# An attention and expert layer on eight cores: the first root on ScalarE and VectorE, and the first pair's projections in another order

### Which function is being tuned?

```python
def layer(x):                       # x: (16, 512, 128) float32
    x = x + attn(layernorm(x))      # 16 heads of 64, softmax over 512 keys, biases on q, k, v and output
    x = x + ffn(layernorm(x))       # 2 shared experts and 16 routed ones, the 4 best by softmax(x @ router_w.T)
    return x

def layernorm(x, eps=1e-5):
    m, v = x.mean(-1, keepdims=True), x.var(-1, keepdims=True)
    return (x - m) / jnp.sqrt(v + eps)

def attn(y):
    q, k, v = y @ Wq.T + bq, y @ Wk.T + bk, y @ Wv.T + bv      # split into heads
    att = softmax(q @ k.T / 8, axis=-1)
    return (att @ v) @ Wo.T + bo
```

### Which lines change?

The first root is taken by ScalarE (square root) and VectorE (reciprocal) in place of GpSimd's power; the norm of the first two tiles comes ahead of the first weights' split on ScalarE; one warming product less. The loads of the biases and the router weights move from ScalarE's queue to SyncE's, behind the first two groups of weights and behind the sixth. The values' tiles 2 and 3 are projected at step 1 of the first pair, into `ps_z`, in which the maxima's products of that pair stood; the second pair's maxima tile 1 goes to `ps_o`. The third pair's keys and queries move from steps 14 and 15 to 8 and 9, and ScalarE's evictions of them with them. Five products with zeros, added to the score banks while they are open, stand at step 1.

```diff
-WARM = 20
+WARM = 19
-PE_FIRST = dict(proj_k=14, proj_q=15, proj_v=None)
-ACT_FIRST = dict(k_in=12, q_hi=15, w_hi=9, v_hi=None)
+PE_FIRST = dict(proj_k=8, proj_q=9, proj_v=None)
+ACT_FIRST = dict(k_in=8, q_hi=12, w_hi=15, v_hi=None)
-PE_FIRST_V = {8: 2, 9: 3}
-ACT_FIRST_V = 8
-DVE_FIRST_V = {1: (0, 1), 5: (2, 3)}
+PE_FIRST_FILL = (2, 3)
+ACT_FIRST_V = 4
+DVE_FIRST_V = {1: (0, 1), 3: (2, 3)}
...
         def max_banks(x, t):
-            return (ps_z, ps_s, ps_o, ps_z)[t] if x == 0 else ps_o if x == 1 and t == 0 else ps_z
+            return (ps_z, ps_s, ps_o, ps_z)[t] if x == 0 else ps_o if x == 1 and t < 2 else ps_z
...
         def v_bank(g, kc):
-            return ps_m[:, kc % 2 if g == 0 else 1, :]
+            if g == 0:
+                return (ps_m if kc < 2 else ps_z)[:, kc % 2, :]
+            return ps_m[:, 1, :]
...
-            for k in range(EARLY + 2):
+            load_w(0)
+            load_w(1)
+            sp.dma_start(b_col[:, :], b_cols).then_inc(S["b_in"], 16)
+            for k in range(2, EARLY + 2):
                 load_w(k)
+            sp.dma_start(rw32[:, :], rwT).then_inc(S["rw_in"], 16)
...
-            rstd_of(0)
-
-            pool.wait_ge(S["rstd_ok"], 1)
...
-            act.dma_start(b_col[:, :], b_cols).then_inc(S["b_in"], 16)
-            act.dma_start(rw32[:, :], rwT).then_inc(S["rw_in"], 16)
...
+            def first_root():
+                act.wait_ge(S["var_ok"], 1)
+                act.activation(ln[:, 2, :], ln[:, 1, :], ACT.Sqrt).then_inc(S["root_ok"], 1)
...
+            first_root()
+            first_norm()
             weights_hi(0)
-            first_norm()
             xT_hi(0)
             weights_hi(1)
...
             weights_hi(2)
+            act.wait_ge(S["pinit"], 1)
+            v_hi(0, 0)
+            v_hi(0, 1)
             weights_hi(3)
...
-            act.wait_ge(S["pinit"], 1)
-            v_hi(0, 0)
-            v_hi(0, 1)
...
             def ln_shift(n):
+                if n == 0:
+                    dve.wait_ge(S["root_ok"], 1)
+                    nc.vector.reciprocal(ln[:, 2, :], ln[:, 2, :]).then_inc(S["rstd_ok"], 1)
...
                 if kc == 0:
-                    if x > 0:
-                        pe.wait_ge(S["o_ok"], x)
+                    pe.wait_ge(*((S["o_ok"], x) if x > 0 else (S["max_ok"], NB + 2)))
...
+            def add_zeros(n):
+                for i in range(n):
+                    mm(ps_s[:, i % 2, :], warm[:, 0:P], warm[:, :], start=False, stop=False, skip_group_check=True)
...
-                        pe.wait_ge(S["max_ok"], 3 if n == 1 and t == 0 else n * NB + t)
+                        if n == 1 and t == 0:
+                            add_zeros(PE_FIRST_FILL[0])
+                            pe.wait_ge(S["max_ok"], 3)
+                        elif n == 1 and t == 2:
+                            pe.wait_ge(S["vlo_ok"], 4)
+                        else:
+                            pe.wait_ge(S["max_ok"], n * NB + t)
                         queries_scores(n, t)
+                    if x == 0 and at == 1:
+                        add_zeros(PE_FIRST_FILL[1])
                     if at == 1:
                         less_maxima(x)
-                    if x == 0 and at in PE_FIRST_V:
-                        pe.wait_ge(S["vlo_ok"], PE_FIRST_V[at] - 1)
-                        project_v(0, PE_FIRST_V[at])
+                    if x == 0 and at == 1:
+                        project_v(0, 2)
+                        project_v(0, 3)
...
                         if x == 0:
-                            pe.wait_ge(S["vlo_ok"], 3)
+                            pe.wait_ge(S["vlo_ok"], 1)
...
-                        pe.wait_ge(*((S["vlo_ok"], 4) if x == 0 else (S["kstep_ok"], x + 3)))
+                        pe.wait_ge(*((S["vlo_ok"], 2) if x == 0 else (S["kstep_ok"], x + 3)))
```

More of the change, by code:

```diff
@@ L158, in preln_layer @@
         names = """ident selz gate_zero w_hi_ok w_lo_ok w_lo_pool warm_ok b_in rw_in rw_ok bv_ok b_turned b_out_ok
-            pinit var_ok ln_chain rstd_ok shift_ok xn_first xn_dve xn_ok xT xT_hi_ok xT_lo_ok x1T_in
+            pinit var_ok ln_chain root_ok rstd_ok shift_ok xn_first xn_dve xn_ok xT xT_hi_ok xT_lo_ok x1T_in
             proj k_in kstep_ok klo_ok qhi_ok qlo_ok vproj vhi_ok vlo_ok smax max_ok neg_ok first_q
```

### Where does the old version spend its time?

The page is one execution under the profiler, slowest core; times in us unless marked ns, Lnnn a source line. Parts: engine busy times, 40 slices in busy tenths (PEclk is TensorE's granted clock), DMA queues, the critical chain, the costliest instruction groups (busy, mean ns, idle before and its releaser), DMA issues.

```text
span 230.4 us, 6426 instructions; the slowest of 8 cores (228.3 to 230.5 us)
## 1 busy us (share of the span) xinstructions
PE 217.7 (94%) x2656; PEld 121.5 (53%) x2656; DVE 182.7 (79%) x301; ACT 136.9 (59%) x247; POOL 176.0 (76%) x176
## 2 busy tenths in 40 slices
PE   7888999999999999999999989999998999999993
PEld 2322466555656566566555555556555557444430
DVE  3496799997999797978979998888898736587464
ACT  2665866758775677576646564956464457538430
POOL 1399889897979798889899987877778964375551
PEclk9997999999999999999999999999999999999999
DMA  6891000000000000000000000000000000000011
GB/s 133 254 305 63 3 3 1 6 0 3 3 0 3 3 3 0 3 1 3 3 0 3 3 1 3 0 3 3 1 3 3 0 3 3 0 0 4 1 46 46
DMA packets 4109, 5.28 MB, mean 23 GB/s; under 512 B 624, under 2 KB 2288, under 8 KB 4080
## 3 DMA queue, kind: packets, MB, share of 16 engines
q1 hardware_dynamic: 3520, 4.72, 7.0%
q10 hardware_dynamic: 560, 0.15, 0.3%
HBM read 4.35 MB, written 0.52 MB: 21 GB/s over the span
## 4 chain that ended last, share of the span: by engine, by line
PE 63%; DVE 23%; issue 6%; ACT 5%; POOL 1%; POOLq 0%; DVEq 0%; ACTq 0%
PE ps_s L861 14%; DVE mx L577 8%; PE ps_o L853 5%; PE ps_o L854 5%; PE ps_o L855 5%; PE ps_z L826 4%; PE ps_m L786 4%; PE ps_m L790 3%; PE ps_m L787 3%; PE ps_s L869 3%; DVE o_sb L588 3%; PE ps_o L939 3%; PE ps_m L891 3%; ACT p L429 3%; DVE q_lo L565 2%
## 5 line engine op out<-in xcount | busy, mean ns | idle before, releaser
L313 POOL TENSOR_TENSOR p_lo<-p 128x512 bf16<-128x512 f32 x126 | 133.3, 1081 | 26.7 <-ACT p L429 26.7
L429 ACT ACTIVATE p<-ps_s 128x512 f32<-128x512 f32 x128 | 69.7, 594 | 57.6 <-PE ps_s L861 30.4
L577 DVE TENSOR_REDUCE mx<-ps_z 128x2 bf16<-128x1024 f32 x61 | 74.5, 1221 | 8.3 <-PE ps_z L826 8.1
L853 PE MATMUL ps_o<-vt,p 128*128 128x65 bf16 x512 | 56.2, 193 | 0.6 <-DVE o_sb L588 0.4
L853 PEld LDWEIGHTS ps_o<-vt,p 128*128 128x128 bf16 x512 | 47.6, 97 | 16.3 <-issue 5.2
L854 PE MATMUL ps_o<-vt,p 128*128 128x64 bf16 x512 | 56.2, 195 | 0.0
L855 PE MATMUL ps_o<-vt,p_lo 128*128 128x65 bf16 x512 | 55.8, 192 | 0.0
L854 PEld LDWEIGHTS ps_o<-vt,p 128*128 128x128 bf16 x512 | 47.7, 97 | 5.6
L855 PEld LDWEIGHTS ps_o<-vt,p_lo 128*128 128x128 bf16 x512 | 47.8, 99 | 0.0
L861 PE MATMUL ps_s<-q_hi,kt 64*128 64x512 bf16 x128 | 25.2, 391 | 2.5 <-ACT p L429 1.7
L861 PE MATMUL ps_s<-q_lo,kt 64*128 64x512 bf16 x128 | 24.6, 380 | 0.0
(11 more groups left out here) (158 smaller groups left out, 374.5 us busy)
## 6 DMA issues: line engine op xcount, KB each, us to landing
w<-w SPq DMA_DIRECT2D x12, 256.0 KB, 8.5
x1T<-yT SPq DMA_DIRECT2D x1, 512.0 KB, 9.8
outT<-o_st SPq DMA_DIRECT2D x4, 128.0 KB, 1.9
y_tok<-y SPq DMA_DIRECT2D x1, 256.0 KB, 10.0
y_tok<-y SPq DMA_DIRECT2D x1, 128.0 KB, 2.7
y_tok<-y ACTq DMA_DIRECT2D x1, 128.0 KB, 3.3
w<-w SPq DMA_DIRECT2D x1, 128.0 KB, 8.3
b_col<-b_cols ACTq DMA_DIRECT2D x1, 12.5 KB, 4.5
```

The lines of the kernel that those rows point to most:

```text
L313: nc.gpsimd.tensor_tensor(p_lo[:, h, kc, :], p32[:, h, kc, :], p_hi(h, kc), ALU.subtract).then_inc(S["plo_ok"], 1)
L429: act.activation(p32[:, h, kc, :], ps_s[:, s % 2, :], ACT.Exp, scale=SCALE).then_inc(S["exp_ok"], 1)
L577: nc.vector.tensor_reduce(mx[:, x % 2, :, t], max_banks(x, t)[:, :, :], AX.X, ALU.max).then_inc(S["max_ok"], 1)
L853: mm(d, ph, vh, start=(kc == 0 and t == 0), stop=False, skip_group_check=True)
```

### How long did it take before?

| | |
|---|---|
| time, median of 3 runs | 232.39 us (231.91 to 232.68) |
| time of the profiled execution | 232.27 us |
| its span, slowest core | 230.4 us (all cores 228.3 to 230.5) |
| PE busy | 217.7 us (94%) |
| DVE busy | 182.7 us (79%) |
| POOL busy | 176.0 us (76%) |
| ACT busy | 136.9 us (59%) |
| chain that ended last | PE 63%, DVE 23%, issue 6%, ACT 5% |

### What happened to the run time?

Faster: a run takes 0.82% less time than it did.

| | before | after |
|---|---|---|
| time, median | 232.16 us (231.91 to 232.68, 4 runs) | 230.40 us (230.24 to 230.43, 4 runs) |
| ratio, 95% interval | | 0.9918 [0.9903, 0.9934] |
| span of the slowest core | 230.5 us | 228.6 us |
| spans of all cores | 228.3 to 230.5 us | 227.9 to 228.6 us |
| PE busy / DVE busy / POOL busy / ACT busy | 217.7 / 182.7 / 176.0 / 136.9 us | 217.2 / 183.2 / 174.8 / 138.5 us |

The change made the kernel 1.76 us faster. Two executions (257.80 and 259.04 us, one of the kernel before and one of a variant) ran slow, with all cores of one die at a mean clock of 0.82 to 0.88, and are left out of every ratio.

What follows compares the result with a forecast made beforehand. The change acts on the first 26 us, behind which TensorE (94% busy) fills the kernel; 0.2 us at the start and 1.3 us from the moved products sum to 1.5 us, 232.4 to 230.9 us, range 229.5 to 232.4.

Steps and rivals of the forecast that it cites:

- The start: Ahead of the first maxima: only the dropped zero product is given back, loads perhaps a little earlier; 0.2 us together.
- The products off the chain: Values' tiles 2 and 3, 2.67 us from 20.22 us at clock 0.50, move into a gap: 1.3 us, clock included.
- the reading of one core as the kernel: At 20.22 to 22.89 us: the chain's 2.67 us at a clock granted at 0.50 counted as the kernel's.
- what takes the gain back: After the move: ScalarE's values' evictions before the third exponential and VectorE's rests before the next maxima take back about half.
- The way to a slower end: Clock stays at 0.50 longer, over third pair's projections; values' rests delay maxima: about 1 us lost, 233.4 us; slower 0.11.

### Why was the prediction right, and where its reasons were off?

**Main cause.** The kernel before lost TensorE's clock at about 19 us on some of its cores in every execution, and its time is that of the slowest core. In its profiled execution four of eight cores were granted 0.50 (1.2 GHz) between about 19 and 22 us, on core 1 after two stretches in which PE was busy for 1.02 of 2 and 1.08 of 2 us. That core needed 19.93 us from the first row maximum of the first pair to the tenth maximum, a stretch that takes 18.35 us at 1.00 (2.4 GHz). Each of 26 executions of that kernel (the profiled one and the 25 that the experiments were compared with) had one to six such cores, seen by a mean clock of 0.992 or 0.993 and a span of about 230 us in place of 229. Five products with zeros at the first pair's first step, and nothing else, took the time from 232.16 to 231.09 us: 1.07 us of the 1.76. This was shown by an experiment that could only add work. The rest is the new order of the projections: 0.24 us up to the tenth maximum and 0.37 us behind it, 1.68 us together; the 0.08 us that are left are about what the start is worth.

The Trainium skill, "TensorE: Matmul & The Clock Gate", Part 1, says that the throttled state is the default and that activity releases it, and that the moment of release varies from run to run. The traces agree with the two states: 0.50 and 1.00 are the two levels of the granted clock here, and values between them stand only for windows in which it changed. What varied in these traces was whether it fell at all: the same program kept its clock on four cores and lost it on four. No wait in this stretch was long: TensorE's idle time ahead of one product was 0.95 us at most, on cores that lost the clock and on cores that kept it.

**The start: 0.2 us expected, 0.1 to 0.3 measured in the changed kernel, with a reason that holds on some cores only.** The argument was that the faster root of the first norm is hidden behind the zero products, which run on until about 8 us, so that only the one product that is dropped counts. Putting the old start back into the changed kernel cost 0.09 us, and 0.29 us without the zeros. The root did reach the normed rows sooner, 0.57 us from the variance to the first of them on VectorE where it had been 1.23 us, and on the slowest core of the changed kernel the transposes of the normed rows on TensorE still began when the zero products ended, at about 8.3 us. Alone, in the kernel whose clock falls, the start was worth 0.54 us (interval of the ratio 0.9968 to 0.9987), which the prediction would not have given: in the kernel before, the zero products ended anywhere between 7.02 and 8.61 us, and on five of the eight cores ScalarE's last normed rows came after them, by up to 1.2 us. There the root was not hidden.

**The products off the chain: 1.3 us expected with the clock, about 1.6 measured, and split wrongly.** The prediction read 2.67 us of values' products on the chain at a clock of 0.50, moved them into the gap ahead of the first exponentials, and let half be taken back by evictions on ScalarE and rests on VectorE. With the new order alone the kernel took 230.54 us, 1.62 less. But on cores that kept their clock the same products were on the chain for 1.4 us only, and moving them won 0.24 us there; four fifths of the 1.4 us were taken back. The trace shows what took most of them. The third pair's keys and queries took the place that the values' products left, and nothing took theirs: in the kernel before they kept TensorE at work from 22.31 us on (core 3, busy for 1.94 of 2 us from 22 to 24 us), and in the changed kernel it is busy there for 1.05 of 2 us, stands idle for 0.95 us and waits for the fifth and sixth exponentials. ScalarE's evictions don't hold these, as ScalarE itself had waited 0.71 us for TensorE's scores, and TensorE was busy for 2.00 of 2 us from 18 to 20 and from 20 to 22 us, where the evictions run. That another product at this place would win the time back was not tested. The rest of the gain was the clock.

Two steps failed. The first is the reading of one core as the kernel: the rows were those of the slowest core, and four others ran without the fall. The second is what takes the gain back: up to 24 us it is the empty place at 22.8 us, and not the evictions and rests. That the sum, 1.5 us, came out near the measured 1.76 us is in part luck, as half of a price that only some cores pay stood in for the price of the fall.

**What was missed: 0.3 us at 43 us.** The prediction ended the change's work at 26 us. But an add over 128x4 elements on VectorE, variance and epsilon of the second norm, took 0.67 to 0.69 us on every core of the kernel before, and 0.31 or 0.32 us on every core of the changed one, and it now starts nearer to the end of GpSimd's running instruction. By the maximum at about 50 us the changed kernel is 0.32 us ahead by this. The add stood on the chain: with this add and the third norm's at 133 us moved into VectorE's idle time, the kernel with the zeros went from 231.09 to 230.56 us, 0.31 us of it by 50 us and about as much behind 133 us. The changed kernel still has the second half to win, as its add at 133 us takes 0.71 us. That the add waits for GpSimd is read from its ends, which fall on the ends of GpSimd's instructions in three kernels; GpSimd was not taken away to test it. The Trainium skill, "SBUF — State Buffer", section "SBUF: two separate sides", says that VectorE and GpSimd share a pair of ports under an exclusive lock that is held for the whole instruction, where the VectorE operation runs in a two-port mode or has two inputs from SBUF. The trace agrees with such a lock: the add ends at 44.43 us and a GpSimd instruction at 44.41 us in the kernel before, both at 43.62 us in the changed one. In which mode the add ran, no row shows.

**The zeros in the changed kernel are not needed.** Without them it took 230.25 us (229.91 to 230.47, against 230.24 to 230.43 with them), and no core lost the clock. The parts don't add: the order alone won 1.62 us, the zeros alone 1.07, and both together with the old start 1.67, because either one keeps the clock, and that gain is had once.

**The way to a slower end** that the prediction named, a clock that falls all the same and for longer, did not come: the clock was kept on every core in the four executions of the changed kernel. With the new order in three variants, twelve further executions, it was kept as well.

### What carries over to other kernels?

Look at the span and granted clock of every core before a slow stretch is costed: where the same program keeps its clock on some cores, the difference between two such cores is the price of the fall, and what a change wins on the undisturbed core is the price of its order. When several parts of a change can each keep the clock, test them one at a time, as only one of them has to stay. When work is moved into a gap, look at what then stands at the place it came from: here a gap of the same size opened there. An operation whose duration differs between two kernels while its size doesn't is worth a look at what the other engine does at its end.

### What did the runs show of the hardware that was not expected?

- The clock fell without a long pause: PE was busy for 1.02 and 1.08 of 2 us on core 1, with idle times of at most 0.95 us between its products. Core 3 of the same execution kept it with 1.02 and 1.06 of 2 us and the same idle times. No core of a profiled execution lost it with more work before 18 us (PE 1.85 of 2 us on core 1, by the zeros) or behind it (2.00 of 2, by the new order). With the zeros before 18 us alone it was not certain: two of fourteen such executions, those at 232.08 and 232.38 us, had one core with a mean clock of 0.990. Those were not profiled, so where it fell there is open.
- Whether a core lost the clock went with how early it reached its first maximum: 12.40 to 12.67 us for the four of before that lost it, 12.70 to 13.17 for three of the four that kept it, but 12.06 for the fourth. With the new start alone the three that lost it had 11.49 to 12.29 us and the others 12.23 to 12.77, and with the zeros or the new order cores from 11.39 to 13.20 us all kept it. It was not settled what links them.
- A new order of TensorE's work at 18 to 22 us showed up at 43 us on VectorE, in the length of a single small add: 0.67 to 0.69 us before, 0.31 or 0.32 us after.
- The load of ScalarE's table took 1.28 us and cost no time that is seen: it ran from 16.11 us, right behind ScalarE's last operation, in its wait for TensorE, and 0.72 us of the wait were left.
